# Small identity products at 17 places of TensorE's program

### Which function is being tuned?

```python
x = x + cosine(ln(x), ctx)              # L0: v.t / (|v||t|)
x = x + experts16_top4(ln(x))           # L0: 2 shared, 16 routed, gelu
x = x + attention16(ln(x), ctx)         # L1: 16 heads of 64
x = x + ternary_glu(ln(x))              # L1: int8 activations, ternary weights
x = x + attention8(ln(x), ctx)          # L2: 8 heads of 64
x = x + small_experts8_top2(ln(x))      # L2: on V = x Wv + bv
x = x + ternary_text(ln(x), ctx)        # L3: two attentions, then f1 (relu), f2
x = x + experts8_top2(ln(x))            # L3: 256 -> 1024 -> 256, relu
```

### Which lines change?

A helper issues n products of the bf16 identity (stationary) with 256 columns read from the identity as bf16, into a PSUM bank that is free at that point and is written again from the start later. It is called at 17 places of the code with the counts below. In `turn` and `count` of `place_and_route`, the wait for the bank's readers is moved ahead of the other wait, so that the helper stands behind it.

```diff
+def keep_running(pe, K, bank, n):
+    for _ in range(n):
+        pe.matmul(bank[:, 0:2 * P], K.identb[:], K.ident[:].bitcast(BF16), start=True, stop=True)
...
 # l0_cosine, end
                 pe.wait_ge(roots, NC)
+                keep_running(pe, K, bank[0], 28)
                 pe.wait_ge(summed, NW)
...
 # l0_ffn, outputs(n)
+                    if n == 6:
+                        keep_running(pe, K, bank[3], 24)
                     pe.wait_ge(hi_done, n + 1)
...
 # l0_ffn, start
+                keep_running(pe, K, bank[4], 26)
                 turn_rows(0)
...
 # cross_attention (H is 16, then 8)
+                keep_running(pe, K, tp, 60 if H == 16 else 32)
                 for n in steps:
...
                         unit(u)
+                        if u == ("x", 0):
+                            keep_running(pe, K, tp, 44)
...
 # l1_ffn, start
+                keep_running(pe, K, gb[0], 76)
                 turn_rows(0)
...
 # l2_ffn, first_products(c)
+                    if c == 2:
+                        keep_running(pe, K, bank[4], 22)
                     pe.wait_ge(v_ok, KD * (c + 1))
...
 # l2_ffn, outputs(c, half)
+                    if c == 0 and half == 0:
+                        keep_running(pe, K, bank[1], 14)
                     pe.wait_ge(t_ok, 3 * (c + 1))
...
 # l2_ffn, start
+                keep_running(pe, K, bank[0], 28)
                 turn_rows(0)
...
 # l2_ffn, end
+                    keep_running(pe, K, bank[0], 38)
                     turn_last(NC - 1)
...
 # text_side: ahead of and inside the three maxima
-                def largest(r):
+                def largest(r, ahead=0, between=0):
+                    keep_running(pe, K, tp[1], ahead)
                     pe.wait_ge(peak, r + 1)
                     pe.transpose(kb_t[0:1, 0:P], item[:, r:r + 1], K.ident[:]).then_inc(turned, 1)
+                    keep_running(pe, K, tp[1], between)
                     pe.wait_ge(topped, r + 1)
...
-                largest(0)
+                largest(0, 0, 4)
+                keep_running(pe, K, tp[1], 16)
                 pe.wait_ge(txt_in, 32)
...
-                largest(1)
+                largest(1, 8, 4)
+                keep_running(pe, K, tp[1], 16)
...
-                largest(2)
+                largest(2, 12, 4)
...
 # place_and_route
                 def turn(c):
+                    pe.wait_ge(xT_ok, KD * c) if c else None
+                    if c != 1:
+                        keep_running(pe, K, turn_b[0], (12, 0, 16, 16)[c])
                     pe.wait_ge(xn_ok, TPC * (c + 1))
-                    pe.wait_ge(xT_ok, KD * c) if c else None
...
                 def count(c):
+                    if c:
+                        pe.wait_ge(pos_ok, c)
+                    if c >= 2:
+                        keep_running(pe, K, count_b, (12, 16)[c - 2])
                     pe.wait_ge(chosen_ok, c + 1)
                     if c:
-                        pe.wait_ge(pos_ok, c)
                         pe.wait_ge(past_ok, c + 1)
...
+                keep_running(pe, K, logit_b, 24)
                 down(0)
...
 # routed_tiles, start
+                keep_running(pe, K, bank[7], 20)
                 turn_input(0)
```

### Where does the old version spend its time?

The page is one execution under the profiler, slowest core; times in us unless marked ns, Lnnn a source line. Parts: engine busy times, 40 slices in busy tenths (PEclk is TensorE's granted clock), DMA queues, the critical chain, the costliest instruction groups (busy, mean ns, idle before and its releaser), DMA issues. The chain is left out here.

```text
span 1624.8 us, 28154 instructions
## 1 busy us (share of the span) xinstructions
PE 1419.4 (87%) x9234; PEld 1130.7 (70%) x9255; DVE 971.6 (60%) x2369; ACT 792.2 (49%) x1923; POOL 615.8 (38%) x812
## 2 busy tenths in 40 slices
PE   6689999599999999958699999788787539999998
PEld 4478888477777777735477766456554429999997
DVE  4768888955555656548856665455586424444443
ACT  2643444465555555528666565342657414334342
POOL 0238999463344443330254544001522431212222
PEclk9799999799999999989899999999898659999999
DMA  8000213219400000010000000100603721222220
GB/s 289 20 21 19 65 54 124 95 59 312 135 2 1 2 1 1 1 39 1 17 1 1 1 1 27 52 1 0 254 1 102 264 98 31 38 38 36 36 37 8
DMA packets 69261, 92.89 MB, mean 57 GB/s; under 512 B 7160, under 2 KB 60416, under 8 KB 68224
## 3 DMA queue, kind: packets, MB, share of 16 engines
q1 hardware_dynamic: 61968, 82.55, 16.2%
q0 software_dynamic: 7152, 8.55, 3.0%
HBM read 56.35 MB, written 35.63 MB: 57 GB/s over the span
## 5 line engine op out<-in xcount | busy, mean ns | idle before, releaser
L1422 POOL TENSOR_SCALAR XT<-XT,l1x_rs 128x256 f32<-128x256 f32 x256 | 118.4, 482 | 189.7 <-DVE l1x_rs L1306 189.7
L1310 DVE TENSOR_REDUCE l1x_nmax<-bank 128x2 f32<-128x512 f32 x128 | 87.5, 685 | 108.9 <-PE bank L1132 108.9
L1249 ACT ACTIVATE XT<-bank,l1x_nmax 128x256 f32<-128x256 f32 x256 | 118.9, 472 | 68.4 <-DVE l1x_nmax L1310 68.4
L2668 POOL DMA_INDIRECT out_x<-XT x39 | 60.7, 1558 | 237.1 <-DVE XT L2763 229.1
L2691 PEld LDWEIGHTS bank<-XT,l3x_qw 128*128 128x128 f32 x1248 | 147.2, 194 | 3.5 <-issue 0.9
L2691 PE MATMUL bank<-XT,l3x_qw 128*128 128x128 f32 x1248 | 147.7, 277 | 1.0 <-issue 0.5
L2703 PE MATMUL bank<-l3x_wd,CT 128*128 x624 | 141.0, 379 | 0.0
L1144 PE MATMUL bank<-ident,XT 128*128 128x128 f32 x768 | 120.8, 280 | 7.5 <-DVE l2x_pt L1317 3.5
L2703 PEld LDWEIGHTS bank<-l3x_wd,CT 128*128 128x128 f32 x624 | 115.6, 190 | 14.1
L855 DVE SCALAR_TENSOR_TENSOR X<-bank,l0f_gates,X 128x256 f32<-128x256 f32 x288 | 118.9, 474 | 2.6 <-PE bank L776 2.5
L1144 PEld LDWEIGHTS bank<-ident,XT 128*128 128x128 f32 x768 | 84.3, 140 | 41.2 <-POOL XT L1422 20.9
(11 more groups left out here) (529 smaller groups left out, 3770.3 us busy)
## 6 DMA issues: line engine op xcount, KB each, us to landing
slots<-blank SPq DMA_DIRECT2D x9, 1987.5 KB, 21.4
l3x_wu<-in_L_ffn_W SPq DMA_DIRECT2D x8, 1024.0 KB
l3x_wd<-in_L_ffn_W SPq DMA_DIRECT2D x8, 1024.0 KB
XT<-slots SPq DMA_DIRECT2D x39, 132.5 KB, 2.1
l0f_wu<-in_L_ffn_upT SPq DMA_DIRECT2D x18, 128.0 KB, 2.1
l0f_wd<-in_L_ffn_downT SPq DMA_DIRECT2D x18, 128.0 KB, 2.3
X<-in_x SPq DMA_DIRECT2D x4, 512.0 KB, 5.6
l0x_later<-in_L_xattn_W_f1T SPq DMA_DIRECT2D x1, 2048.0 KB
```

What stands on the lines that cost most here:

```text
L1249: act.activation(pr[n % 3][:, i, q, :], sc[(2 * n + i) % 3][:, q * S:(q + 1) * S], ACT.Exp, bias=nmax[:, n % 3, i, q:q + 1], accum_out=sum ...
L1310: dve.tensor_reduce(nmax[:, n % 3, i, :], sc[(2 * n + i) % 3][:].rearrange("p (q s) -> p q s", q=QT), AX, ALU.max, negate=True).then_inc(m ...
L1422: pool.tensor_scalar(t, t, rs[:, n % 3, i, q:q + 1], 1.0, ALU.mult, ALU.mult).then_inc(norm_ok, 1)
```

### How long did it take before?

| | |
|---|---|
| time, median of 3 | 1616.82 us (1614.81 to 1618.86) |
| the profiled execution's own time | 1626.62 us |
| its span | 1624.8 us |
| TensorE matmul busy | 1419.4 us (87%) |
| DVE / ACT / POOL busy | 971.6 / 792.2 / 615.8 us |
| mean granted clock | 0.94 |

### What did the forecast say?

About 71 us of TensorE work ran at a granted clock near 0.5, so at most 35 us could come off. Terms 12.5 + 4 + 4 + 1 - 6 = 15.5 us off 1616.8 gave 1601 us, between 1591 and 1612.

### What happened to the run time?

Faster: a run takes 0.66% less time than it did.

The changed kernel takes 1608.16 us (median of 7, 1601.82 to 1610.29), beside 1616.87 us for the kernel before (median of 7, 1614.81 to 1619.54): ratio 0.9934, 95% interval 0.9920 to 0.9947. The profiled execution took 1605.18 us, with a span of 1603.4 us.

What follows compares the result with a forecast made beforehand.

Steps and rivals of the forecast that it cites:

- Where a backlog of products is waited for I count the full half of the time at the low clock.: Six places, among them the second feed-forward layer's start: half the low-clock TensorE work comes off, 12.5 us in sum.
- The routing gives 4.: Routing of the last stage, 1256 to 1304 us: a full clock behind the waits takes 4 us off.
- The text products and the other small places give 1.: Text products and the remaining small places: together they take 1 us off.
- The first feed-forward and the ternary one give 4 together.: Starts of these two layers, where TensorE work alternates with DVE and ACT: 4 us off together.
- The overruns cost 6.: Small products that run late: 4 us lost at the start of the 16-head attention, 2 for the rest.
- All 616 are at most 80 us.: TensorE time of all added small products, at most 0.13 us each at the full clock, laid into waits.
- The later products of the second feed-forward stage: Middle of the second feed-forward layer's first products, counted as a waited-for backlog: 2.5 us off.

### Why the prediction held within its range, and which of its terms did not

I forecast 1601 us, 15.5 off, from 1591 to 1612; measured were 1608.2, a ratio of 0.9934, which is 10.7 us off 1616.9 (the medians differ by 8.7). The main cause is the one forecast: TensorE's granted clock. With the products cut from 256 columns to 8, the same number at the same places, the kernel took 1616.6 us beside 1619.1 for the kernel before (ratio 0.9989, interval 0.9974 to 1.0003), and the clock stood at 0.50 for 193 us of the span, as without any (194 and 180 in two traces); with 256 columns it stood there for 95. The Trainium skill, page "TensorE: Matmul & The Clock Gate", Part 1, says the same of the direction: "the default state is throttled, and activity releases the throttle." The traces agree: 0.50 behind the waits before, 1.00 behind most of them now.

Eight traces of seven kernels (two of the kernel before) allow a sum by stretches. They are of the kernel before and the changed kernel, and of the changed kernel with the calls kept only ahead of the last stage, kept only in the last stage, without the five calls of the routing, with 8 columns, and without 142 of the products (those in the first feed-forward stage, around the first of the last stage's three maxima, and in the routing). Each figure is the mean time between two DVE instructions, over the traces whose program has the full products of that stretch, less the mean over the others (the one with 8 columns among them); where no kernel added anything the stretches agree within 0.2 us, the start of the program apart. For the routing the trace with the 7.13 us of idle POOL is left out; the end of the cosine stage is left out too, since the clock fell there, ahead of any small product, in four of the eight.

| stretch | forecast | measured |
|---|---|---|
| start of the ternary feed-forward | part of -4 | -2.5 |
| first feed-forward stage | part of -4 | +0.8 |
| start of the 16-head attention | +4 | +0.5 |
| start of the 8-head attention | -2.0 | -2.0 |
| start and first products of the second feed-forward | -1.8 | -1.0 |
| its later products | -2.5 | -2.4 (-3.2 in three traces of four, 0 in one) |
| its end (last transposes) | in -1 | -0.7 |
| first maximum and text products | in -1 | +1.8 |
| f1 products (the matrix product behind the second maximum) | -2.5 | -2.5 |
| start of placing and routing | -2.2 | -2.2 |
| routing, first choice to the tiles | -4 | -0.5 (62.0 us; the others 61.8 to 63.4) |
| first expert tiles | -1.5 | -0.8 (-1.3 in three, +0.7 in one) |

The measured column adds up to -11.5 us, near the 10.7 of the times. In seven rows the traces with the products and those without don't overlap. In five they do, and there the figure may be nothing: the first feed-forward stage, the start of the 16-head attention, the later products of the second feed-forward stage, the routing and the first expert tiles. Another 2 us of the forecast's overruns had no place of their own. Term by term:

- *Where a backlog of products is waited for I count the full half of the time at the low clock.* It held at three of six places: at f1, the start of placing and routing and the 8-head attention the forecast and the measured gain agree within 0.1 us. At the start of the second feed-forward stage 1.0 us came of 1.8, at the first expert tiles 0.8 of 1.5; the sixth is the last point below. At the expert tiles the 20 small products can't start before the stage does. They take 4.4 us at the low clock, and the first transposes come 1.1 us late, which the forecast left out.
- *The routing gives 4.* This is the step that failed: 0.5 us came of it, no more than the traces differ by. The products there are not the path: POOL issues 32 scatters one after the other, one every 1.27 us, and from the first to the last it takes 39.5 us with the small products and 39.8 without. With the five calls of the routing alone taken out the kernel took 1606.7 us beside 1618.9 (ratio 0.9907, interval 0.9875 to 0.9939), no slower than the changed one. I had taken busy time at a low clock for time on the path, without asking who else was full in that stretch.
- *The text products and the other small places give 1.* The sign was wrong for the first maximum. The 20 small products make the text products faster (4.5 us for 5.7), TensorE then waits 2.07 us for ACT's copies, in place of 1.57, and the clock is down when the attention begins, whose products are awaited. The stretch takes 24.0 to 24.5 us in the three traces with them and 22.3 to 22.7 in the five without, a cost of 1.8 us. Without these calls (and those of the routing and of the first feed-forward stage) the kernel took 1602.7 us beside 1619.1, ratio 0.9896.
- *The first feed-forward and the ternary one give 4 together.* The ternary one gave 2.5, the first one nothing: the mean is 0.8 us longer, and the traces without the products differ by 1.2 among themselves. A loss of 1.4 us in its middle is there with its two calls taken out too, so they are not its cause; what is stays open.
- *The overruns cost 6.* They cost less: 15 of the 26 groups of small products end with no idle time ahead of the next real product, but at the start of the 16-head attention, where I took 4 us, little is lost: the late transposes are made up behind them, and 0.5 us remains, less than the 1.2 by which the traces without them differ.
- *All 616 are at most 80 us.* They took 86.8, since some run at the low clock (20 of them in 4.43 us, 0.22 each).
- The later products of the second feed-forward stage I had placed wrongly: the low stretch that I read in the kernel before (7 us of work at 0.51) comes behind a wait of 1.64 us in the output products, with no small products near it. The clock fell in that part of the stage in all four traces without the early products and in one of four with them. That they keep it up there isn't shown.

In sum, the gains fell short by 9.5 us: 3.5 at the routing, where next to nothing was to be had, 2.3 at the first feed-forward stage and the ternary one, 2.1 at the first maximum and the small places, 1.6 elsewhere. The allowance for overruns was 5.5 us too large and hid over half of that. That the sum still fell within the range is in part luck.

### What carries over to other kernels?

Small products ahead of a wait pay where a backlog of TensorE work is released behind it and the next engine's work hangs on that backlog; at three of six such places here the gain was half the time at the low clock, elsewhere less. They gave nothing where another engine was full (count its instructions from end to end). They cost at one place where the sped-up work ran into a second wait and the clock was low behind it, and at another where they could start only with the stage and held up its first work by 1.1 us. A pair of profiled spans can differ by twice the real gain: a second trace of the unchanged kernel costs one run and tells which stretches change by themselves.

### What did the runs show of the hardware that was not expected?

- Narrow products don't hold the clock. 616 products of 8 columns, each with its own load of 128x128 weights, left the time at the low clock at 193 us.
- One and the same program keeps the clock in one execution and loses it in another. Near the end of the cosine stage, ahead of any small product and with the same program in all eight traces, the clock fell in four traces (in three of them from 57.0 to 63.8 us), and the stage's end took 13.65 us; in the other four it took 11.1 us. At the first expert tile the clock came back 4.8 or 1.1 us after the real work began, with 20 small products ahead of it both times.
- The start of the program, up to the DVE work that stands at 39 us in the first trace, took 34.5 to 39.7 us, whatever the kernel. That is 5 us, beside the 8.5 us between executions of the changed kernel (1601.8 to 1610.3).
- One trace in eight had an 8 us wait in the routing, in which POOL idled 7.13 us while the product that DVE waited for had ended 5 us earlier. Its cause wasn't found.
